# Quarter sums stored and loaded back from ScalarE's list, and the lists of four engines in a new order

**Profile.** How to read it: one execution, slowest core, us unless ns; L and a number is a source line. 1 busy time by engine, 2 the same in 40 slices (tenths; PEclk the granted TensorE clock), 3 DMA queues, 4 the chain that set the end, 5 groups by cost and what they waited for, 6 DMA issues and landing times. The chain is left out here.

```text
span 801.8 us, 12223 instructions
## 1 busy us (share of the span) xinstructions
PE 642.9 (80%) x3860; PEld 528.7 (66%) x3860; DVE 531.2 (66%) x1357; ACT 337.8 (42%) x826; POOL 175.3 (22%) x244
## 2 busy tenths in 40 slices
PE   0353279696988979886989888897989799899996
PEld 0152158584967768675968677675968588688775
DVE  0865849486767876686668764795668767677312
ACT  0000317272553617272555526472555427275651
POOL 1102222222223112322232112322232112311000
PEclk9996558798896959797797959996797959799999
DMA  9996898969696969889596959888597969620011
GB/s 311 322 314 144 234 271 221 277 188 310 170 322 135 320 143 292 241 236 283 168 316 168 328 122 288 237 261 245 159 317 176 333 126 333 143 52 31 5 32 35
DMA packets 64589, 172.55 MB, mean 215 GB/s; under 512 B 4456, under 2 KB 54824, under 8 KB 58378
## 3 DMA queue, kind: packets, MB, share of 16 engines
q1 hardware_dynamic: 32512, 110.11, 37.5%
q0 software_dynamic: 27648, 49.55, 34.0%
q10 hardware_dynamic: 4362, 12.07, 4.4%
HBM read 158.99 MB, written 12.73 MB: 214 GB/s over the span
## 5 line engine op out<-in xcount | busy, mean ns | idle before, releaser
L605 PE MATMUL psO<-W,act 128*112 128x192 f32 x1344 | 283.9, 359 | 14.1 <-ACT act L729 9.1
L892 DVE TENSOR_REDUCE R<-X 128x42 f32<-128x1344 f32 (+1 forms) x112 | 235.3, 2140 | 36.6 <-DMA X<-in_x 36.3
L605 PEld LDWEIGHTS psO<-W,act 128*112 128x112 f32 x1344 | 237.2, 195 | 32.2 <-ACT act L729 14.0
L729 ACT ACTIVATE act<-psF 128x392 f32<-128x392 f32 x192 | 95.4, 497 | 188.3 <-PE psF L593 183.4
L344 POOL DMA_DIRECT2D X<-in_x x64 | 85.2, 1331 | 40.6 <-DMA X<-in_x 33.8
L593 PE MATMUL psF<-Stk,M1S 104*128 104x392 bf16 x192 | 70.6, 368 | 5.1 <-ACT act L729 4.2
L736 ACT ACTIVATE obuf<-psO 112x192 f32<-112x192 f32 x112 | 36.2, 323 | 65.0 <-PE psO L609 64.7
L544 PE MATMUL psS<-FM,UB 64*112 64x196 f32 x192 | 62.1, 503 | 0.1
L482 PE MATMUL psA<-TMR,P 49*98 49x108 f32 x64 | 14.8, 376 | 57.5 <-POOL P L360 57.5
L544 PEld LDWEIGHTS psS<-FM,UB 64*112 64x112 f32 x192 | 51.5, 279 | 10.6 <-issue 8.0
L482 PEld LDWEIGHTS psA<-TMR,P 49*98 49x98 f32 x64 | 10.8, 245 | 62.0 <-POOL P L360 54.8
(11 more groups left out here) (192 smaller groups left out, 906.1 us busy)
## 6 DMA issues: line engine op xcount, KB each, us to landing
X<-in_x SPq DMA_DIRECT2D x48, 1344.0 KB, 10.1
X<-in_x SPq DMA_DIRECT2D x64, 672.0 KB, 10.5
X<-in_x POOLq DMA_DIRECT2D x64, 672.0 KB, 9.7
out<-obuf ACTq DMA_DIRECT2D x16, 588.0 KB, 3.6
patch_sums<-R POOLq DMA_DIRECT2D x16, 147.0 KB, 6.4
Praw<-patch_sums POOLq DMA_DIRECT2D x16, 147.0 KB, 5.7
W1T<-in_w1t ACTq DMA_DIRECT2D x1, 576.0 KB
W<-in_w ACTq DMA_DIRECT2D x1, 576.0 KB
```

The source lines that it names most:

```text
L605: pe.matmul(to, act_sb[u % 2][:, m, i * OT:(i + 1) * OT], W2[:, m, :], start=(m == 0), stop=False)
L729: act.activation(act_sb[u % 2][:, n // 2, (n % 2) * (GT // 2):(n % 2 + 1) * (GT // 2)], psF[:, 0:GT // 2], ACT.Gelu).then_inc(act_F1.sem, 1)
L892: dve.tensor_reduce(R[:, r, t * TQ * N:(t + 1) * TQ * N].rearrange("p (q j) -> p q j", q=TQ), v, AX.XY, ALU.add).then_inc(dve_L, 1)
```

**Old kernel.**

- median of three runs: 805.67 us (798.75 to 807.29)
- the profiled execution: 803.36 us, its span 801.8 us
- mean granted TensorE clock: 0.845
- busy: PE, VectorE, ScalarE, GpSimd: 642.9, 531.2, 337.8, 175.3 us
- feed-forward matmuls, L605 PE: x1344, 283.9 us
- sum tiles, L892 DVE: x112, 235.3 us, mean 2140 ns
- gelu, L729 ACT: x192, 95.4 us; idle before them 188.3 us
- store of the sums, L391: x16, idle before them 168.2 us; 6.4 us from issue to landing
- load back, L397: x16, 5.7 us from issue to landing
- first and last sum tile start: 22.3 and 713.8 us

**Task.**

```python
pooled = x.reshape(B, C, n, 16, n, 16).sum(axis=(3, 5))      # B=64, C=12, n=14
h = einsum('bcij,ce->bije', pooled, channel_weights).reshape(B, 196, 192)
# attention on z = layernorm(h): q, k, v, causal softmax, output projection
selection = softmax((z @ sel_w + sel_b) / temperature)[..., 1:]
_, idx = top_k(selection[..., 0], 14)
h = h + z.at[idx].add((attn_output * selection)[idx])
y = layernorm(h)
h = h + gelu(y @ in_weight.T + in_bias) @ out_weight
```

**Patch.** Store and load back leave GpSimd's list and stand in ScalarE's, the store behind the second stack copy (K:k2), the load behind gelu 4 (f:4). All four lists are in a new order; in three of them some lags change with it.

```diff
@@ -383,20 +383,7 @@
                     pool.wait_ge(act_K.sem, act_K.at(g, "M"))
                     pool.tensor_tensor(d2[:, :, :], d1[:, :, :], SP[:, :, 3, :], ALU.subtract).then_inc(pool_K.sem, 1)
 
-            def step_R(g, u, name):
-                r = u % 2
-                if name == "st":
-                    pool.wait_ge(dve_L, XT * g + XT)
-                    by_itself(pool)
-                    pool.dma_start(scratch[bass.ds(g, 1)].rearrange("o p q -> (o p) q"), R[:, r, :]).then_inc(sums_out[r], 16)
-                else:
-                    pool.wait_ge(sums_out[r], landed(g, r))
-                    if exists(g - 2):
-                        pool.wait_ge(pool_P.sem, pool_P.at(g - 2, "q23"))
-                    by_itself(pool)
-                    pool.dma_start(Praw[:, r, :], sums_in[bass.ds(g, 1)].rearrange("o p q -> (o p) q")).then_inc(sums_back[r], 16)
-
-            plan = ("X:2:1 P:s:2 X:4:1 K:v:2 K:d1:2 X:6:1 K:d2:2 X:0:0 R:st:1 R:ld:1 c:s:4").split()
+            plan = ("X:4:1 X:6:1 K:v:2 K:d1:2 K:d2:2 X:0:0 c:s:4 X:2:0 P:s:1").split()
 
             def body(i, k):
                 for what in plan:
@@ -408,8 +395,6 @@
                         add_halves(g, int(step))
                     elif stage == "P":
                         sum_quarters(g, u % 2)
-                    elif stage == "R":
-                        step_R(g, u, step)
                     elif stage == "K":
                         stage_K(g, u, step)
                     elif u % 2:
@@ -608,10 +593,10 @@
                         pe.wait_ge(act_K.sem, act_K.at(g, "k2"))
                     pe.matmul(to, Stk2[u % 2][:, i * OT:(i + 1) * OT], RS[:, :], start=False, stop=True).then_inc(pe_F2.sem, 1)
 
-            plan = ("o:1.2:2 o:2.0:2 o:2.1:2 o:2.2:2 o:3.0:2 o:3.1:2 o:3.2:2 K:tr1:1 S:et:2 f:0:1 K:tr2:1 o:4.0:2 "
-                    "o:4.1:2 S:g:2 A:sl:1 f:1:1 o:4.2:2 f:2:1 at:0:2 f:3:1 at:1:2 at:2:2 f:4:1 o:5.0:2 f:5:1 A:st:1 "
-                    "o:5.1:2 f:6:1 G:ga:1 f:7:1 o:5.2:2 f:8:1 G:u:1 f:9:1 A:tm:0 o:6.0:2 C:xt:2 f:10:1 S:sc:1 "
-                    "o:6.1:2 C:fa:2 o:6.2:2 A:zt:0 f:11:1 C:fb:2 o:0.0:1 o:0.1:1 o:0.2:1 C:f2:2 o:1.0:1 o:1.1:1").split()
+            plan = ("o:0.2:2 o:1.0:2 A:zt:1 o:1.1:2 o:1.2:2 o:2.0:2 o:2.1:2 o:2.2:2 S:et:2 o:3.0:2 o:3.1:2 S:g:2 "
+                    "K:tr1:1 o:3.2:2 K:tr2:1 f:0:1 o:4.0:2 A:sl:1 o:4.1:2 at:0:2 at:1:2 at:2:2 f:1:1 o:4.2:2 f:2:1 "
+                    "A:st:1 o:5.0:2 f:3:1 G:ga:1 f:4:1 o:5.1:2 f:5:1 G:u:1 f:6:1 o:5.2:2 C:xt:2 o:6.0:2 f:7:1 C:fa:2 "
+                    "S:sc:1 f:8:1 o:6.1:2 f:9:1 o:6.2:2 f:10:1 A:tm:0 f:11:1 C:fb:2 o:0.0:1 o:0.1:1 C:f2:2").split()
 
             def body(i, k):
                 for what in plan:
@@ -689,6 +674,17 @@
                         act.wait_ge(pe_F2.sem, pe_F2.at(g - 2, f"o{FT - 1}"))
                     act.activation(by_tile(Stk2[u % 2]), tokens_by_tile(psA[:, :].bitcast(bf16)[0:SK, 0:GT]), ACT.Copy).then_inc(act_K.sem, 1)
 
+            def step_R(g, u, name):
+                r = u % 2
+                if name == "st":
+                    act.wait_ge(dve_L, XT * g + XT)
+                    act.dma_start(scratch[bass.ds(g, 1)].rearrange("o p q -> (o p) q"), R[:, r, :]).then_inc(sums_out[r], 16)
+                else:
+                    act.wait_ge(sums_out[r], landed(g, r))
+                    if exists(g - 2):
+                        act.wait_ge(pool_P.sem, pool_P.at(g - 2, "q23"))
+                    act.dma_start(Praw[:, r, :], sums_in[bass.ds(g, 1)].rearrange("o p q -> (o p) q")).then_inc(sums_back[r], 16)
+
             def step_G(g, u, name):
 
                 act.wait_ge(pe_G.sem, pe_G.at(g, "rs"))
@@ -739,9 +735,9 @@
                     act.dma_start(og[bass.ds(g, 1)].rearrange("o p q -> (o p) q"),
                                   obuf[u % 2][:, :, :].rearrange("p i e -> p (i e)")).then_inc(y_out[u % 2], 16)
 
-            plan = ("S:e1:2 O:0:2 S:e2:2 K:M:1 S:e3:2 S:e4:2 S:e5:2 O:1:2 K:L:1 S:n:2 K:k1:1 O:2:2 S:t:2 K:k2:1 "
-                    "f:0:1 O:3:2 f:1:1 f:2:1 f:3:1 f:4:1 f:5:1 f:6:1 O:4:2 f:7:1 O:5:2 f:8:1 G:rs:1 f:9:1 f:10:1 "
-                    "C:XH:2 C:ga:2 O:6:2 f:11:1 A:fm:0 C:gb:2 A:e:0 K:H:0 S:e0:1").split()
+            plan = ("S:e2:2 S:e3:2 S:e4:2 S:e5:2 O:0:2 A:fm:1 S:n:2 A:e:1 O:1:2 K:H:1 S:t:2 K:M:1 K:L:1 K:k1:1 O:2:2 "
+                    "K:k2:1 R:st:0 f:0:1 O:3:2 f:1:1 f:2:1 O:4:2 f:3:1 f:4:1 R:ld:0 f:5:1 G:rs:1 f:6:1 O:5:2 C:XH:2 "
+                    "C:ga:2 f:7:1 f:8:1 f:9:1 f:10:1 O:6:2 f:11:1 C:gb:2 S:e0:1 S:e1:1").split()
 
             def body(i, k):
                 for what in plan:
@@ -757,7 +753,7 @@
                     elif stage == "f":
                         step_F1(g, u, int(step))
                     else:
-                        {"A": step_A, "G": step_G, "K": step_K, "S": step_S}[stage](g, u, step)
+                        {"A": step_A, "G": step_G, "K": step_K, "R": step_R, "S": step_S}[stage](g, u, step)
 
             weights()
             periods(nc.scalar, body, 6, 2)
@@ -1075,8 +1071,8 @@
                     for m in range(3):
                         weights_heads(m)
 
-            plan = ("A:slots:2 L:0:0 G:ga:2 C:xh:3 G:u:2 A:var:1 A:log:1 A:var2:1 S:sc:2 L:1:0 L:2:0 A:sel:1 S:ri:2 "
-                    "L:3:0 L:4:0 L:5:0 L:6:0 S:g:2 A:top:1 C:os:3 S:at:2").split()
+            plan = ("C:os:4 S:g:3 A:top:2 S:at:3 A:slots:2 G:ga:2 C:xh:3 L:0:0 G:u:2 L:1:0 S:sc:2 A:var:1 A:log:1 "
+                    "A:var2:1 S:ri:2 L:2:0 L:3:0 L:4:0 A:sel:1 L:5:0 L:6:0").split()
 
             def body(i, k):
                 for what in plan:

```

**Effect.** Faster: a run takes 11.5% less time than it did.

| | before | after |
|---|---|---|
| median of four runs | 804.79 us (798.75 to 807.29) | 712.16 us (710.08 to 713.05) |
| ratio, 95% interval | | 0.8855 [0.8801, 0.8909] |
| span of the profiled execution | 801.8 us | 709.7 us |
| mean granted TensorE clock | 0.845 | 0.935 |

What follows compares the result with a forecast made beforehand. The prediction took a new loop through gelus, token matmul and stacks to bound the kernel at 42.5 us a period: 1.3 us off 15 or 16 periods, about 20 us, giving 786 us, between 762 and 822.

Steps and rivals of the forecast that it cites:

- The wait it removes: TensorE's idle wait for the sums at the token matmul, 29.5 us over ten periods, 3 us each, would be cut.
- The old loop: Sums' trip through four engines, 15.5 us, plus VectorE's some 28 us, made 43.5 us; would fall to about 38.
- the new price: The token matmul comes later against the gelus, making a new loop of 40 to 46 us, taken as 42.5.
- second loop: Gelu 0 to token matmul, 20 or 26 us, then stacks to first gelu, 8 plus 11: 40 to 46 us.
- The sum: With a 42.5 us period, 1.3 us off each of 15 or 16 periods, about 20 us in all.
- Freeing GpSimd: GpSimd no longer blocks 7 us between store and load, so its accumulating loads go out sooner; no gain sized.
- The strongest way to the other side: ScalarE blocked at the store, gelus behind it: period 45 us instead of 44, about 822 us; slower by over 1% 0.25.
- Fill and drain: Time before and after the repeating periods, claimed unchanged, with 88 us of drain.

**Why the prediction had the side right and the size wrong.**

- **Main cause.** The kernel before was set by a loop: the sums' trip through device memory (15.5 us from the last sum tile to the token matmul), then about 28 us of VectorE, and nothing for VectorE or TensorE to do in the end of the trip. The new lists put work into it: scores and the chosen rows' first matmuls on TensorE, sum tile 1 and the softmax pass on VectorE. With the token matmul moved behind this work in the old lists, and the transfers left to GpSimd, the kernel took 731.72 us (ratio 0.909), 75.0 of the 92.6 us. With the token matmul moved in TensorE's list but VectorE's list as before it took 771.52 us: TensorE's part is not enough. VectorE's part alone was not tried.
- **The wait it removes** was forecast at 3 us in each period, and it went: TensorE idled 29.5 us for the sums between 200 and 640 us, and 1.6 us after. That step held.
- **The old loop**, the trip and then VectorE, was forecast to shrink from 43.5 to about 38 us, of 15 to 18 and roughly 20. That was about right: in the four periods between 200 and 560 us in which the token matmul waited for the sums, the trip took 17.3 to 17.8 us and VectorE's part 18.8 to 19.0. The 20 was partly luck. The softmax pass and tile 1, which the forecast took out of the 28 us, leave 22.5. The rest is, by its size, a wait that it did not name, VectorE's for the last exponential: 27.1 us between 200 and 640 us before, 3.2 after, about 2.4 us a period.
- **The step that failed is the new price.** The prediction put a second loop on top: on TensorE from gelu 0 to the token matmul (20 us, or 26 with the chosen rows), and from there through the stacks back to gelu 0 (19 us). It made 40 to 46 us of it and took 42.5. The loop exists, and its second half was sized well: 368.17 to 387.35 is 19.2 us. The first half, forecast at 26 us with the chosen rows, measured 18.9 (387.35 to 406.23), with TensorE busy 18.7 us of it at a granted clock of 1.00; over the ordinary periods between 200 and 600 us it is 18.9 to 19.6 with the chosen rows and 18.2 to 19.1 without. So the second loop is 38.1 us in this period and not 45. It does hold the token matmul back there, by 1.8 us, so the forecast of a second limit was right and its size wrong; 15 periods at 5.4 us less than 43.4 give 81 us, a time near 725.
- **Why that half was sized too long** is argued, as the prediction does not say from which rows it took 20 and 26. In the trace before, the entries that the new order puts ahead of the token matmul stand right behind the wait, at a granted clock of 0.50: twelve score entries in 4.26 us and sixteen of the chosen rows in 3.59, which took 2.24 and 1.94 us at 1.00. From 464.72 to 477.27 all of it is such entries, 12.6 us, an estimated 6.3 at full clock, and 26 less 6.3 is 19.7. Those durations were a consequence of the wait that the same forecast removed.
- **The sum was loose too.** Its terms, 20 or 26 and 19, are 39 or 45 us and not 40 to 46, and 42.5 is 0.9 us under the period of 43.4, not 1.3. By its own terms the gain would have been about 13 us and not 20. This is small beside the term above.
- **The clock** had no term in the forecast. The Trainium skill, "TensorE: Matmul & The Clock Gate", section "HAM oscillation — how this bites in real kernels", describes this pattern: a wait for data in each step sends the array back to half rate, so each next step starts slow. The trace agrees: idle from 460.0 to 463.75 us, then 0.50 until about 477 us, and such a stretch, 9 us or longer, behind nine of the ten token matmuls around it; after the change the mean is 0.935 for 0.845 and the same matmuls are busy 59.8 us less. But the clock alone isn't the cause: with the wait left in and partly filled by extra matmuls the clock went to 0.911 and the time only to 790.33 us, 2% less. At nearly the same clock, 0.904 and 0.916, the two kernels with the moved token matmul took 771.52 and 731.72 us.
- **Freeing GpSimd** was counted as part of the gain, without a size. It is worth a few microseconds or nothing: with the new lists and both transfers issued by GpSimd ahead of its scatter the kernel took 716.87 us (0.890 [0.885, 0.896] against 0.8855 [0.8801, 0.8909]), with the same period. Issued by ScalarE in the old lists they went with a slower kernel, 839.93 us; in the period looked at the store came 2.8 us after the sums, and not 0.8.
- **The strongest way to the other side**, ScalarE blocked at the store with the gelus behind it, cost little: between 200 and 640 us the gelus waited 6.0 us for the last sum tile and 15.3 for the store's landing, under 2 us a period, and the period is the same 37.4 us with and without ScalarE in it.
- **Fill and drain** unchanged: 3.0 us less and 0.1 more.
- **Left open:** the 15 us between the token matmul's move alone (731.72) and all new lists with GpSimd's transfers (716.87). It is 1.0 us in each of 15 periods (38.4 and 37.4), and VectorE's wait for the last exponential fell from 36.2 us to 3.0 between 200 and 640 us, but which of the remaining moves did it wasn't tried. Nor was it tried what bounds the kernel now. The share of the transfers is 0.99 to 1.06 in nine of eleven periods, against 0.85 on average before, which speaks for the loads; VectorE waited only 7.0 us for tiles of x between 200 and 640 us, which speaks against them.

**What to carry to other kernels.**

Where a round trip through memory sits in a loop, look for work that every engine in the loop can do during it. Moved behind such work on TensorE alone, the token matmul gave 4% here, and most of the wait turned up on VectorE; on both it gave 9%. Durations of matmuls read just behind a wait of TensorE need not be those that remain when the wait is gone (4.26 and 2.24 us for the same twelve here): take them from rows at full clock before adding up a new order. Where the transfers stood in GpSimd's list mattered far more here (781.34 or 716.87 us) than which engine issued them (716.87 or 712.16).

**What the runs showed of the hardware.**

- A store of 147 KB issued by GpSimd right behind an accumulating load of 672 KB, within 2.5 us of it, took 12.5 us from issue to landing (median), and GpSimd waited 9 to 15 us for it. Issued mostly about 4 us behind such a load it took 8.7, and 9 to 11 us behind it, in the kernel before, 6.4. The first two kernels differ in nothing but the place of the two transfers in GpSimd's list, and took 781.34 and 716.87 us; whether the distance to the load alone makes the landing slow was not tried.
- The issue of the store takes 0.62 us on GpSimd and 0.41 on ScalarE's queue (medians). The Trainium skill, "DMA: Bandwidth & Descriptors", section "SWDGE vs HWDGE vs iDMA", calls the path of the latter faster in setup; for the issue the trace agrees. The landing was no sooner: 6.4 us from GpSimd before, 8.9 from ScalarE after, with the transfer engines at a share of 1.00 instead of 0.85.
- Four microseconds of idle TensorE were followed by some 14 us at half clock although it was busy 13.74 of 13.80 us there; the clock went back up only near 477 us.
